# Running the score transposes, the attention output and the projection one window behind the softmax

**Profiler page.** One profiled execution on the slowest core, in us unless ns is written; L12 is line 12 of the kernel. 1 busy time (PEld: TensorE's weight loads), 2 busy tenths in 40 slices (PEclk: granted clock), 3 DMA queues, 4 the chain that ended last, 5 costly groups with the idle time before them and its releaser, 6 DMA issues.

```text
span 3541.0 us, 61526 instructions; the slowest of 8 cores (3529.5 to 3541.0 us)
## 1 busy us (share of the span) xinstructions
PE 2998.3 (85%) x23572; PEld 2026.8 (57%) x23572; DVE 940.3 (27%) x1750; ACT 1249.4 (35%) x2719; POOL 183.2 (5%) x324
## 2 busy tenths in 40 slices
PE   1777777777776677099999999999999999999997
PEld 0333433434443343077777777777777777777775
DVE  1334333333433343012222212222122221222211
ACT  0244434434343345023333433334333342333423
POOL 1001010101001100000000000000000000000000
PEclk9888888888887788599999999999999999999998
DMA  8234334333435321801111111111111111111100
GB/s 131 57 90 113 82 105 111 89 99 90 111 96 131 99 90 54 275 31 43 49 43 37 43 43 49 43 44 41 37 49 43 49 37 37 49 43 49 40 33 24
DMA packets 108735, 245.71 MB, mean 69 GB/s; under 512 B 11424, under 2 KB 44192, under 8 KB 108448
## 3 DMA queue, kind: packets, MB, share of 16 engines
q0 software_dynamic: 43744, 138.96, 14.9%
q1 hardware_dynamic: 64704, 102.82, 9.4%
HBM read 175.16 MB, written 102.76 MB: 78 GB/s over the span
## 4 chain that ended last, share of the span: by engine, by line
PE 57%; SPq 2%; ACT 0%; DMA 0%; issue 0%; DVE 0%; POOL 0%; ACTq 0%; DVEq 0%; POOLq 0%
PE psum_qkv L955 19%; PE psum_O L936 10%; PE psum_S L964 9%; PE psum_TR L964 9%; PE psum_O L940 9%; SPq L913 1%; SPq L894 1%; SPq L893 0%; DMA y1fm_sb<-y1fm_scr 0%; ACT y L1112 0%; ACT y2sq L1095 0%; ACT y2sq L1092 0%; ACT L1092 0%; DVE y2pre L1005 0%; DVE h_bf L985 0%
## 5 line engine op out<-in xcount | busy, mean ns | idle before, releaser
L955 PE MATMUL psum_qkv<-y1fm_sb,wgT 128*128 128x256 bf16 x6144 | 797.0, 273 | 80.6 <-DMA y1fm_sb<-y1fm_scr 80.6
L955 PEld LDWEIGHTS psum_qkv<-y1fm_sb,wgT 128*128 128x128 bf16 x6144 | 601.4, 98 | 307.6 <-issue 80.8
L1042 ACT ACTIVATE sg_bf<-psum_qkv 128x256 bf16<-128x256 f32 x768 | 293.0, 382 | 1181.3 <-PE psum_S L964 674.8
L936 PE MATMUL psum_O<-wdT,h_bf 128*128 128x512 bf16 x1536 | 581.9, 379 | 0.7 <-DVE h_bf L985 0.7
L940 PE MATMUL psum_O<-wdT,h_bf 128*128 128x512 bf16 x1536 | 582.0, 379 | 0.0
L964 PE MATMUL psum_S<-y1fm_sb,wuT 128*128 128x256 bf16 x3072 | 398.9, 273 | 0.0
L964 PE MATMUL psum_TR<-y1fm_sb,wuT 128*128 128x256 bf16 x3072 | 398.1, 273 | 0.0
L985 DVE TENSOR_TENSOR h_bf<-psum_S,sg_bf 128x256 bf16<-128x256 f32 x384 | 163.1, 425 | 813.3 <-PE psum_O L936 704.0
L985 DVE TENSOR_TENSOR h_bf<-psum_TR,sg_bf 128x256 bf16<-128x256 f32 x384 | 163.1, 425 | 793.5 <-PE psum_O L936 661.5
L492 PE MATMUL psum_qkv<-wqkv_bf,x_fm 128*128 128x512 bf16 x816 | 311.7, 382 | 30.3 <-DVE q_tm L525 26.2
L964 PEld LDWEIGHTS psum_S<-y1fm_sb,wuT 128*128 128x128 bf16 x3072 | 301.0, 98 | 35.2
(11 more groups left out here) (144 smaller groups left out, 2438.4 us busy)
## 6 DMA issues: line engine op xcount, KB each, us to landing
xr<-x SPq DMA_DIRECT2D x64, 512.0 KB, 4.0
y1dbg<-y_f POOLq DMA_DIRECT2D x64, 512.0 KB, 3.1
y1r<-y1dbg SPq DMA_DIRECT2D x64, 512.0 KB, 4.1
out<-y POOLq DMA_DIRECT2D x64, 512.0 KB, 2.9
y1fm_scr<-y1fm_stage POOLq DMA_DIRECT2D x8, 2048.0 KB, 8.2
y1fm_sb<-y1fm_scr SPq DMA_DIRECT2D x256, 64.0 KB, 2.7
xt_bf<-x POOLq DMA_DIRECT2D x34, 256.0 KB, 9.6
wqkv_bf<-wqkv POOLq DMA_DIRECT2D x8, 768.0 KB, 27.9
```

What stands on the lines that cost most here:

```text
L936: b.inc(t_.matmul(down_ps[:, 1024 * rs:1024 * rs + 512], lhsT, wdT[:, hc, 0:512], start=(hc == 0), stop=(hc == 23), skip_group_check=True) ...
L955: b.inc(t_.matmul(gate_ps[hsl], wgT[:, hc, 128 * dc:128 * (dc + 1)], y1fm_sb[:, gsl, dc, :], start=(dc == 0), stop=(dc == 7)), "T", 1)
L1042: b.inc(a.activation(sg_bf[:, hsl, :], gate_ps[hsl], AF.Silu), "A", 1)
```

**Old kernel.**

| what | value |
|---|---|
| time, median of 2 runs | 3545.08 us (3544.19 to 3545.98) |
| time of the profiled execution | 3543.25 us |
| span of the slowest core in it | 3541.0 us |
| busy PE, ACT, DVE | 2998.3, 1249.4, 940.3 us |
| 400 to 600 us (attention): busy PE of 200 us, granted clock | 148.73 us, 0.85 |
| 1600 to 3541 us (feed-forward): busy PE of 1941 us, granted clock | 1916.41 us, 0.99 |

**Computes.**

```
qkv = x @ W_qkv + b_qkv                          # x: 16 x 4096 x 1024, 16 heads of 64
# windows of 256 tokens, step 128; per head, q, k, v are 64 x 256 (features x tokens)
attn = softmax(einsum('dw,ew->de', q, k) / 8)    # 64 x 64 per head and window
o = einsum('de,ew->dw', attn, v)                 # windows laid end to end, cut to 4096 tokens
x = layernorm(x + o @ W_out + b_out)
h = silu(x @ wg.T) * (x @ wu.T)                  # hidden 3072, int32 weights / 127
x = layernorm(x + h @ wd.T)
```

**Change tried.** The loop gets one more pass per sequence, and each pass works on two windows. The window t-1 (`have_w1`) gets its scores and softmax, and the window t-2 (`have_w2`) its transposes, product with V, projection and layer norm. On ACT the exponential stands behind the eight copies to `attn_out`; on DVE the rest of the softmax is the last work of the pass. `a_bd` gets two buffers, and `q_tm`, `k_tm`, `v_tmp` and `v_fm` go from two to three; `xt_bf` and `w_in_bf` go from four to three, so x is loaded three blocks ahead and a weight load waits for the transposes of the third job before it. The last pass of a sequence has no Q, K and V. The rest of the rewritten lines follows from this.

```diff
-    xt_bf = SA("xt_bf", [128, 4, D], BF16)
+    xt_bf = SA("xt_bf", [128, 3, D], BF16)
...
-    q_tm = SA("q_tm", [128, 2, D], BF16)
-    k_tm = SA("k_tm", [128, 2, D], BF16)
-    v_tmp = SA("v_tmp", [128, 2, D], BF16)
-    v_fm = SA("v_fm", [128, 2, 8, 128], BF16)
+    q_tm = SA("q_tm", [128, 3, D], BF16)
+    k_tm = SA("k_tm", [128, 3, D], BF16)
+    v_tmp = SA("v_tmp", [128, 3, D], BF16)
+    v_fm = SA("v_fm", [128, 3, 8, 128], BF16)
...
-    a_bd = SA("a_bd", [128, 8, 128], BF16)
+    a_bd = SA("a_bd", [128, 2, 8, 128], BF16)
...
-    w_in_bf = SW("w_in_bf", [128, 4, HID], BF16)
+    w_in_bf = SW("w_in_bf", [128, 3, HID], BF16)
...
-            for t in range(TB):
+            for t in range(TB + 1):
...
+                have_qkv = t < TB
+                have_w1 = 1 <= t <= NW
+                have_w2 = t >= 2
+                abase = [b.cnt["A"]]
+                off_exp = 9 if have_w2 else 1
 
                 prep_loads(2)
-                emit_xload(gt + 4)
+                if have_qkv:
+                    emit_xload(gt + 3)
 
...
-                        lw = lastwin(gt - 2)
+                        lw = lastwin(gt - 3)
...
+                if have_w1:
+                    n1 = t - 1
+                    gw1 = s * NW + n1
+                    s_sl0 = (s * TB + n1) % 3
+                    s_sl1 = (s * TB + n1 + 1) % 3
+                    gt_n1 = s * TB + n1 + 1
                     sfree = tr_banks[1][1]
+                    exp_done[gw1] = ("A", abase[0] + off_exp)
...
-                if t >= 1:
-                    abase = [b.cnt["A"]]
-                    exp_done[gw] = ("A", abase[0] + 1)
...
+                if have_w2:
+                    n = t - 2
+                    gw = s * NW + n
+                    sl0 = (s * TB + n) % 3
+                    sl1 = (s * TB + n + 1) % 3
+                    wpar = gw % 2
 
                     flush_typf(which=1)
 
                     @blk.tensor
-                    def _(t_, gw=gw):
+                    def _(t_, gw=gw, wpar=wpar):
                         b.wait(t_, "T", bd_done[gw])
                         b.wait(t_, "T", oevac_done.get(gw - 1))
...
-                                               a_bd[:, hp, 0:64], ident_sb[:, :]), "T", 1)
+                                               a_bd[:, wpar, hp, 0:64], ident_sb[:, :]), "T", 1)
...
+                    w2ctx = (gw, s, n) if have_w2 else None
+                    w1gw = gw1 if have_w1 else None
...
-                        b.wait(a, "A", ssub_done[gw])
-                        b.wait(a, "A", scale_done.get(gw - 1))
-                        b.inc(a.activation(aexp[:, :], ssub[:, :], AF.Exp, scale=0.125), "A", 1)
-                        b.wait(a, "A", o_mm_done[gw])
-                        b.wait(a, "A", proj_done.get(2 * (gw - 2) + 1))
...
+                        if w1gw is not None:
+                            b.wait(a, "A", ssub_done[w1gw])
+                            b.wait(a, "A", scale_done.get(w1gw - 1))
+                            b.inc(a.activation(aexp[:, :], ssub[:, :], AF.Exp, scale=0.125),
                                   "A", 1)
...
+                if have_w1:
+                    @blk.vector
+                    def _(v, gw1=gw1):
+                        b.wait(v, "V", exp_done[gw1])
+                        b.wait(v, "V", b.tok("V"))
+                        b.inc(v.reduce_sum(asum[:, :],
+                                           aexp[:, :].rearrange("p (s x) -> p s x", s=8),
+                                           axis=AX.X), "V", 1)
+                        b.wait(v, "V", b.tok("V"))
+                        b.inc(v.reciprocal(arecip[:, :], asum[:, :]), "V", 1)
+                        b.wait(v, "V", b.tok("V"))
+                        ar = arecip[:, :].unsqueeze(2).broadcast_to([128, 8, 64])
+                        b.inc(v.tensor_tensor(a_bf[:, :].rearrange("p (s x) -> p s x", s=8),
+                                              aexp[:, :].rearrange("p (s x) -> p s x", s=8),
...
+                        b.wait(v, "V", at_mm_done.get(gw1 - 2))
+                        b.wait(v, "V", memset_tok)
+                        wp1 = gw1 % 2
+                        b.inc(v.tensor_copy(
+                            a_bd[0:64, wp1, :, 0:64],
+                            a_bf[0:64, :].rearrange("p (h x) -> p h x", h=8)), "V", 1)
+                        b.inc(v.tensor_copy(
+                            a_bd[64:128, wp1, :, 64:128],
+                            a_bf[64:128, :].rearrange("p (h x) -> p h x", h=8)), "V", 1)
```

More of the change, by code:

```diff
@@ L161, in _ @@
             b.inc(g.memset(ones1[:, :], 1.0), "G", 1)
-            b.inc(g.memset(a_bd[:, :, :], 0.0), "G", 1)
+            b.inc(g.memset(a_bd[:, :, :, :], 0.0), "G", 1)
             b.inc(g.memset(lneps[:, :], float(EPS)), "G", 1)
@@ L253, in emit_xload @@
             s2, t2 = gt2 // TB, gt2 % TB
-            xsl = gt2 % 4
+            xsl = gt2 % 3
             @blk.gpsimd
             def _(g, s2=s2, t2=t2, gt2=gt2, xsl=xsl):
-                b.wait(g, "G", tx_done.get(gt2 - 4))
+                b.wait(g, "G", tx_done.get(gt2 - 3))
                 b.inc(g.dma_start(xt_bf[:, xsl, :], x_h.ap()[s2, 128 * t2:128 * (t2 + 1), :]),
@@ L369, in prep_load @@
             load_src, n_el, _batches = wprep_jobs[i]
-            sl = i % 4
+            sl = i % 3
             sp = i % 2
@@ L374, in _ @@
             def _(g, i=i, sl=sl, load_src=load_src, n_el=n_el):
-                b.wait(g, "G", tw_prev.get(i - 4))
+                b.wait(g, "G", tw_prev.get(i - 3))
                 b.inc(g.dma_start(w_in_bf[:, sl, 0:n_el], load_src), "wc%d" % sl, 16)
@@ L450, in prep_loads @@
                 i = wprep_ld[0]
-                if i >= 4 and (i - 4) not in tw_prev:
+                if i >= 3 and (i - 3) not in tw_prev:
                     break
@@ L468, in build_program @@
         emit_xload(2)
-        emit_xload(3)
         emit_xtr(0)
@@ L512, in _ @@
                     @blk.vector
-                    def _(v, gt=gt, sl=sl, p=p):
+                    def _(v, gt=gt, sl3=sl3, p=p):
                         b.wait(v, "V", qkv_half[(gt, p, 0)])
-                        lw = lastwin(gt - 2)
+                        lw = lastwin(gt - 3)
                         if p == 0:
@@ L522, in _ @@
                         else:
-                            b.wait(v, "V", tv_done.get(gt - 2))
+                            b.wait(v, "V", tv_done.get(gt - 3))
                             dst = v_tmp
-                        b.inc(v.tensor_copy(dst[:, sl, 0:512], psum_qkv[:, 0:512]), "V", 1)
+                        b.inc(v.tensor_copy(dst[:, sl3, 0:512], psum_qkv[:, 0:512]), "V", 1)
                         evac_half[((gt, p), 0)] = b.tok("V")
                         b.wait(v, "V", qkv_half[(gt, p, 1)])
-                        b.inc(v.tensor_copy(dst[:, sl, 512:1024], psum_qkv[:, 512:1024]),
+                        b.inc(v.tensor_copy(dst[:, sl3, 512:1024], psum_qkv[:, 512:1024]),
                               "V", 1)
@@ L531, in emit_qkv_pass, with _ @@
                     evac_done[(gt, p)] = b.tok("V")
-                emit_qkv_pass(0)
-                emit_qkv_pass(1)
-                if t >= 1:
[L537 to L542, removed]
+                if have_qkv:
+                    emit_qkv_pass(0)
+                    emit_qkv_pass(1)
+                if have_w1:
[4 more added lines that the diff above has]
+                    gt_n1 = s * TB + n1 + 1
                     sfree = tr_banks[1][1]
+                    exp_done[gw1] = ("A", abase[0] + off_exp)
                     @blk.tensor
-                    def _(t_, gw=gw, sl0=sl0, sl1=sl1, s=s, n=n, gt_n1=gt_n1, sfree=sfree):
+                    def _(t_, gw1=gw1, s_sl0=s_sl0, s_sl1=s_sl1, gt_n1=gt_n1, sfree=sfree):
                         b.wait(t_, "T", evac_half[((gt_n1, 1), 0)])
-                        b.wait(t_, "T", ssub_done.get(gw - 1))
+                        b.wait(t_, "T", ssub_done.get(gw1 - 1))
                         b.wait(t_, "T", sfree)
@@ L554, in _ @@
                                 h = 2 * hp + par
-                                for j, slj in enumerate((sl0, sl1)):
+                                for j, slj in enumerate((s_sl0, s_sl1)):
                                     b.inc(t_.matmul(
@@ L561, in _ @@
                                         skip_group_check=True), "T", 1)
-                    s_mm_done[gw] = b.tok("T")
+                    s_mm_done[gw1] = b.tok("T")
                     @blk.vector
-                    def _(v, gw=gw):
-                        b.wait(v, "V", s_mm_done[gw])
+                    def _(v, gw1=gw1):
+                        b.wait(v, "V", s_mm_done[gw1])
                         b.wait(v, "V", b.tok("V"))
@@ L571, in _ @@
                         b.wait(v, "V", b.tok("V"))
-                        b.wait(v, "V", exp_done.get(gw - 1))
+                        b.wait(v, "V", exp_done.get(gw1 - 1))
```

(135 more changed lines are left out.)

47 lines of the change are left out of this document (1 added, 46 removed).

**Forecast.** In the attention stage PE, busy about three quarters of the time, was taken to wait for the softmax on DVE. 3545 - 104 (wait) - 40 (clock) + 28 (drains) + 8 (copy of Q) = 3437 us, range 3370 to 3505 us.

**Effect.** The kernel now needs 2.2% less time.

The kernel after takes 3469.47 us (median; lowest 3463.01 us) against 3545.56 us before. The ratio is 0.978, with a 95% interval of 0.9769 to 0.9791: 2.2% faster. The profiled execution took 3466.38 us, with spans of 3453.4 to 3464.8 us.

The account below looks back on a forecast made before the run.

Parts of the forecast that it names:

- wait for the scores: Attention stage: PE's wait for the softmax on DVE before the score transposes goes, minus 104 us over 32 windows.
- new waits in the full passes: Softmax behind the residual adds on DVE delays the first copy of Q by some tenths, about 8 us in all.
- drains: Two passes without Q, K and V projections to cover the layer norm: up to 14 us each, 28 us in all.
- clock: Projection and weight transposes before it: about 40 us comes back of 57 us lost to the lower clock level.
- The way to a slower kernel: Later weight load exposed once per pass, 8 us in 28 passes, 224 us: about 3690 us; slower by over 2%: 0.05.

**Why the prediction was right in direction, and which terms were off.**

**The main cause.** PE stood idle 3.3 us in each of 32 passes, 104.2 us in all, because the transposes of the scores had to wait for the softmax of their own window. The change takes the softmax out of that path twice: PE reads scores that were finished a pass earlier, and on DVE the softmax no longer stands ahead of the copy of the transposed scores that PE needs next. The first alone is not enough: with PE's dependence moved back one window and nothing else (so that each window used the scores of the one before it) the kernel was only 0.6% faster (ratio 0.9943), as PE's wait reappeared at the next step at 136.0 us, where both waits together had been 137.8 us. The second cannot be had without the first, since the copy would then stand ahead of the softmax that makes what it copies. With the exponential and the softmax put to the end of their queues as well, and no extra passes, the ratio was 0.9725. How much of this the exponential's place on ACT does was not tried by itself. The new numbers of buffers alone gave 1.000.

**The forecast was 3437 us, the kernel took 3469 us: 76 us gained, not 108 us.** The time is inside the stated range of 3370 to 3505 us, and the main term, 104 us for the wait, held; three other terms were mis-sized, and their errors hardly cancelled (28 and 15 us too hopeful, 11 us too careful). The first three rows are read from the waits of PE in the attention stage, and the clock is the remainder; PE's busy time over the span, 27.7 us shorter (2970.6 instead of 2998.3 us for as many matmuls), comes near it:

| term | forecast, us | measured, us |
|---|---|---|
| wait for the scores | -104 | -104 |
| new waits in the full passes | +8 | +36 |
| drains | +28 | +17 |
| clock | -40 | -25 |
| sum | -108 | -76 |

**The first step that failed: that the softmax's new place on DVE, behind the residual adds, would delay the first copy of Q by some tenths per pass, 8 us in all, and that no other wait would grow.** The full passes got 36 us of new waits: 16.9 us for the copy of Q, 12.9 us for the rescaled weight tiles, 8.1 us for the transposed scores, 7.3 us for the attention output, less 9.2 us for the copies of V. I had estimated only the first. For the normal passes its cause is shown: with the softmax moved ahead of the residual adds the wait for Q was 0.73 us, as before the change, instead of 1.13 us; the 24 passes of this kind make up about 10 of the 16.9 us, near the 8 us forecast. The other 7 us lie in four passes with waits of 1.95 to 3.77 us, where the adds come late and the softmax adds to them (1108.14 to 1113.33 us in one of them); moving it ahead of the adds did not shorten these. The transposed scores now come right behind the transposes of V, so their copy is the third of three DVE copies of 0.7 us in a row (603.08 to 605.17 us). For the weight tiles the pace is DVE's: from the transposes of the normalized rows to those of the weights it took 2.44 us before (639.44 to 641.88 us) and takes 2.47 us after (606.74 to 609.21 us). PE does its part in 0.62 instead of 1.03 us and waits 1.85 instead of 1.40 us. What the clock gives there, the wait takes. Booked with the clock, these 12.9 us would leave about 12 us of the clock's 40 and 23 us of new waits, so which of the two terms failed more is a matter of where they are put.

**The second: that about 40 us would come back from the clock, most of them in the projection.** I took the gap of 3.3 us as the cause of the slow matmuls at the start of the projection. They are still there after the change. The groups of before and then of after, over the attention stage (count | busy us, mean ns):

```profile
L713 PE MATMUL psum_O<-wout_bf,attn_out 128*128 128x512 bf16 x512 | 225.0, 440 | 1.6 <-ACT attn_out L762 1.6
...
L680 PE MATMUL psum_O<-at_bf,v_fm 128*64 128x64 bf16 x2048 | 61.4, 241 | 33.6 <-DVE at_bf L663 33.6
```

```profile
L697 PE MATMUL psum_O<-wout_bf,attn_out 128*128 128x512 bf16 x512 | 227.0, 443 | 8.4 <-ACT attn_out L751 8.4
...
L663 PE MATMUL psum_O<-at_bf,v_fm 128*64 128x64 bf16 x2048 | 48.7, 198 | 43.5 <-DVE at_bf L646 41.7 <-issue 1.8
```

The projection's matmuls kept their mean of 440 and 443 ns, and in the pass of after at 611.91 us they still begin at 0.63 us before they return to 0.38 us. What became faster is the product with V (241 to 198 ns) and the transposes around it. The Trainium skill, page "TensorE: Matmul & The Clock Gate", section "HAM oscillation — how this bites in real kernels", describes a matmul loop that waits for a DMA in every turn and so starts every turn at the lower clock. This trace agrees in that the lower level comes back: 31 of the 32 projections, before and after, have matmuls slower than 0.5 us beside those of 0.38 us. It differs in the waits, none of which is for a DMA or longer than 1.85 us in the pass at 585.67 us. Such waits do not always bring it: in the run with the new order and no extra passes 7 of the 32 projections have no such matmul, one of them (from 416.99 us) behind waits of 1.47, 1.85 and 1.35 us.

**The drains were right as a mechanism, too high in sum.** I had taken up to 14 us for each of the two passes that have no Q, K and V to cover the layer norm. With the drain between the sequences taken out the span was 13.4 us shorter, so that one had its forecast size. Both together came to less than 28 us: PE waited 17.2 us for the layer norm in all, and without any extra pass (each window with the scores of the one before it, the same order, the old slots for Q, K, V and the weights) the span was 15.8 us shorter. Why the last drain costs so little was not tried.

**The way to a slower kernel did not open.** It was that with three weight slots instead of four the later load would be exposed once per pass, 224 us in all. The weight loads land about 6 us after their issue, and in the pass of after the first is used 10.8 us after it (599.81 to 610.60 us). With the new numbers of slots alone the ratio was 1.000, and in the new order PE's waits for the weight tiles were 122.4 us with four slots and 119.9 us with three.

**Where no weights are transposed, next to nothing was gained.** The last passes took 34 us before and after. There PE lost a wait of 3.11 us and got longer ones elsewhere, the largest 2.48 instead of 0.40 us for the attention output, since ACT's table load moved from the exponential to the front of these copies. The Trainium skill, page "ScalarE: Activation LUTs", section "What ACT_TABLE_LOAD costs", gives about 1283 ns for the load; the trace agrees, with 32 loads of 1283 ns in front of them. In the timeline the load stands directly in front of the copies (1256.36 to 1257.66 us), so its 1.28 us would be most of the 2.1 us; a run without it was not made.

**What to carry to other kernels.**

When PE waits for another engine's chain, moving PE's dependence back by one turn is half of the work: follow that engine's queue to the next thing that PE needs from it, and move the chain behind that too. After a long wait is gone, price every handover that it had covered, and do not book the whole of the lost clock to the longest gap: here the lower level came back later in nearly every pass without it. A pipeline stage that is drained at each outer turn can cost a wait per turn (13.4 us for the one tried here) that carrying it across the boundary takes away.

**What the runs showed of the hardware that was not expected.**

The clock still fell with the 3.26 us wait gone, in the pass shown behind short PE bursts with waits of 1.32, 1.85 and 1.35 us between them: 31 of 32 projections had slowed matmuls before and after, with means of 440 and 443 ns. What fell was the time at the lower level, from a mean granted clock of 0.85 to 0.93 between 400 and 600 us. Waits of that length are not enough by themselves, as 7 of 32 projections ran at 0.38 us throughout in the new order without extra passes.

The table load changed its place with the order of ACT's work: behind the layer norm it now stands in front of a plain copy, 32 times 1283 ns, where it had stood in front of the exponential. Only the first window of each sequence, whose pass has no such copies, still has it there (2 loads).
